# A router's second exponential made from a tanh, and the last router's first exponential moved ahead of its mixture's gelus

## What was changed

Only the routers of the second layer (mixtures 2 and 3) are touched, in three ways. The second exponential is no longer an Exp: ScalarE takes t = tanh(x/2), and VectorE makes exp(x) = (1+t)/(1-t) of it in four operations ahead of the gates. The step is no longer among those for which `load_table` is called. For mixture 3 alone, `router_exp.3` moves on ScalarE from behind `hidden.49` to ahead of `hidden.44`, and `logits.3` moves on TensorE from behind `up.45` to ahead of `up.44`. `top_exp` keeps its two places, behind `hidden.32` and `take_values.15` and behind `hidden.50`.

```diff
 # "tensor" list
-        turn_hid.3 up.44 up.45 logits.3 turn_values.22 up.46 up.47 up.48 up.49 up.50 up.51 down.44 down.45 up.52 up.53
+        turn_hid.3 logits.3 up.44 up.45
+        turn_values.22 up.46 up.47 up.48 up.49 up.50 up.51 down.44 down.45 up.52 up.53 down.46 down.47 up.54 values.23
 # "scalar" list
-        take_values.22 take_hid.3 hidden.44 hidden.45 hidden.46 hidden.47 hidden.48 hidden.49 router_exp.3 hidden.50
-        top_exp.3 hidden.51 hidden.52 take_values.23 hidden.53 hidden.54 hidden.55 hidden.56 take_gates.3 hidden.57
+        take_values.22 take_hid.3 router_exp.3 hidden.44
+        hidden.45 hidden.46 hidden.47 hidden.48 hidden.49 hidden.50 top_exp.3 hidden.51 hidden.52 take_values.23
...
+            def top_tanh(i):
+
+                act.wait_ge(top_centred.sem, top_centred.at(i, 1))
+                act.activation(eprob[:, :, :], logit[:, :, :], ACT.Tanh, scale=0.5).then_inc(top_exps_done.sem, 1)
+
             def function_of(what, i):
 
-                if what in ("exp", "router_exp", "top_exp", "tanh"):
+                if what in ("exp", "router_exp", "tanh"):
                     return ACT.Exp
                 if what == "hidden" and layer_of(i // 2 // E) == 1:
                     return ACT.Gelu
...
                 elif what == "top_exp":
-                    centre_exp(top_centred, top_exps_done, i - B, eprob)
+                    top_tanh(i - B)
...
                     v.wait_ge(top_exps_done.sem, top_exps_done.at(f - B, 1))
+                    later(v.tensor_scalar(logit[:, :, :], eprob[:, :, :], -1.0, 1.0, ALU.mult, ALU.add))
+                    link(v.tensor_scalar(eprob[:, :, :], eprob[:, :, :], 1.0, None, ALU.add))
+                    link(v.reciprocal(logit[:, :, :], logit[:, :, :]))
+                    link(v.tensor_tensor(eprob[:, :, :], eprob[:, :, :], logit[:, :, :], ALU.mult))
                     link(v.tensor_tensor(g, eprob[:, :, :], sel[:, :, :], ALU.mult))
```

More of the change, by code:

```diff
@@ L115 @@
-        down.46 down.47 up.54 values.23 up.55 down.48 down.49 up.56 down.50 down.51 down.52 down.53 down.54 down.55
-        turn_gates.3 up.57 b2.3 up.58 down.56 up.59 down.57 up.60 up.61 up.62 up.63 turn_values.23 down.58 down.59
-        down.60 down.61 down.62 down.63 turn_ao.5 o.5
+        values.1 turn_max.4 up.5 mix.1 scores.10 down.0 q.2 subtract.4 scores.11 down.1 down.2 up.6 turn_max.5
+        scores.12 up.7 scores.13 turn_hid.1 down.3 q.3 down.4 down.5 down.6 down.7 turn_max.6 spread.8 up.8 subtract.5
@@ new lines @@
+        spread.9 turn_values.1 up.9 spread.10 scores.14 subtract.6 scores.15 spread.11 up.10 down.8 down.9 scores.16
+        turn_max.7 scores.17 k.3 up.11 turn_max.8 subtract.7 values.2 spread.12 scores.18 turn_values.2 values.3
+        subtract.8 scores.19 turn_values.3 spread.13 scores.20 scores.21 turn_ao.0 turn_max.9 down.10 spread.14
+        down.11 turn_max.10 up.12 o.0 subtract.9 up.13 spread.15 subtract.10 scores.22 scores.23 scores.24
+        turn_gates.0 turn_max.11 up.14 b2.0 down.12 subtract.11 down.13 up.15 scores.25 scores.26 scores.27
@@ new lines @@
+        turn_max.12 up.16 down.14 down.15 subtract.12 turn_max.13 up.17 logits.1 values.4 up.18 subtract.13 scores.28
+        turn_x.2 turn_values.4 scores.29 qk.2 up.19 scores.30 scores.31 up.20 turn_max.14 qk.3 values.5 up.21
+        turn_max.15 values.6 subtract.14 turn_values.5 up.22 v.2 turn_values.6 subtract.15 up.23 v.3 most.0 most.1
+        values.7 down.16 down.17 most.2 most.3 turn_gates.1 up.24 down.18 down.19 most.4 most.5 up.25 down.20 down.21
+        up.26 most.6 most.7 down.22 down.23 down.24 most.8 down.25 most.9 turn_most.2 up.27 most.10 b2.1 up.28 most.11
@@ new lines @@
+        score.0 up.29 down.26 most.12 most.13 up.30 turn_values.7 down.27 score.1 up.31 most.14 most.15 values.8
+        turn_ao.1 down.28 down.29 o.1 score.2 score.3 down.30 turn_most.3 down.31 score.4 score.5 turn_values.8
+        values.9 score.6 score.7 values.10 turn_x.3 turn_values.9 score.8 score.9 values.11 v.4 turn_values.10 fill.2
+        turn_values.11 values.12 turn_ao.2 score.10 score.11 turn_values.12 o.2 fill.1 score.12 qk.4 score.13
+        values.13 score.14 score.15 turn_hid.2 values.14 turn_values.13 logits.2 turn_values.14 up.32 v.5 values.15
@@ new lines @@
+        fill.4 up.33 turn_values.15 qk.5 fill.5 most.16 most.17 up.34 down.32 most.18 turn_ao.3 up.35 o.3 most.19
+        down.33 most.20 most.21 up.36 down.34 most.22 down.35 up.37 most.23 turn_gates.2 up.38 most.24 most.25 b2.2
+        up.39 down.36 most.26 most.27 down.37 up.40 down.38 most.28 most.29 up.41 turn_most.4 down.39 up.42 most.30
+        most.31 down.40 up.43 score.16 down.41 down.42 turn_most.5 score.17 down.43 score.18 score.19 values.16
+        score.20 score.21 turn_values.16 values.17 score.22 score.23 values.18 turn_values.17 score.24 score.25
@@ new lines @@
+        turn_values.18 values.19 score.26 score.27 turn_values.19 values.20 turn_ao.4 score.28 score.29 o.4
+        turn_values.20 values.21 score.30 score.31 turn_values.21 values.22 turn_hid.3 logits.3 up.44 up.45
+        turn_values.22 up.46 up.47 up.48 up.49 up.50 up.51 down.44 down.45 up.52 up.53 down.46 down.47 up.54 values.23
+        up.55 down.48 down.49 up.56 down.50 down.51 down.52 down.53 down.54 down.55 turn_gates.3 up.57 b2.3 up.58
+        down.56 up.59 down.57 up.60 up.61 up.62 up.63 turn_values.23 down.58 down.59 down.60 down.61 down.62 down.63
@@ L118 @@
+        turn_ao.5 o.5
     """,
@@ L124 @@
         take_values.2 take_values.3 exp.8 take_ao.0 hidden.12 tanh.12 exp.9 hidden.13 exp.10 tanh.13 take_gates.0
[L125 to L133, removed]
@@ L134 @@
-        take_most.5 exp.33 exp.34 exp.35 take_values.16 exp.36 exp.37 take_values.17 exp.38 exp.39 take_values.18 exp.40
-        exp.41 take_values.19 exp.42 exp.43 take_ao.4 take_values.20 exp.44 exp.45 take_values.21 exp.46 exp.47
-        take_values.22 take_hid.3 hidden.44 hidden.45 hidden.46 hidden.47 hidden.48 hidden.49 router_exp.3 hidden.50
-        top_exp.3 hidden.51 hidden.52 take_values.23 hidden.53 hidden.54 hidden.55 hidden.56 take_gates.3 hidden.57
-        hidden.58 hidden.59 hidden.60 hidden.61 hidden.62 hidden.63 take_ao.5
+        hidden.14 tanh.14 exp.11 hidden.15 tanh.15 hidden.16 tanh.16 hidden.17 tanh.17 router_exp.1 exp.12
@@ new lines @@
+        take_values.4 exp.13 hidden.18 take_x.2 tanh.18 high.2 hidden.19 tanh.19 hidden.20 tanh.20 high.3
+        take_values.5 hidden.21 tanh.21 take_values.6 exp.14 hidden.22 take_v.2 tanh.22 exp.15 hidden.23 tanh.23
+        take_values.7 take_gates.1 hidden.24 tanh.24 hidden.25 tanh.25 hidden.26 tanh.26 take_most.2 hidden.27 tanh.27
+        hidden.28 tanh.28 exp.16 hidden.29 tanh.29 hidden.30 tanh.30 exp.17 hidden.31 tanh.31 take_values.8 take_ao.1
+        exp.18 exp.19 take_most.3 exp.20 exp.21 take_values.9 exp.22 exp.23 take_values.10 take_x.3 exp.24
@@ new lines @@
+        take_values.11 exp.25 take_v.4 take_values.12 take_ao.2 exp.26 exp.27 exp.28 high.4 exp.29 take_values.13
+        exp.30 take_hid.2 take_values.14 exp.31 router_exp.2 hidden.32 take_values.15 top_exp.2 hidden.33 high.5
+        hidden.34 take_ao.3 hidden.35 hidden.36 hidden.37 take_gates.2 hidden.38 hidden.39 hidden.40 hidden.41
+        take_most.4 hidden.42 hidden.43 exp.32 take_most.5 exp.33 exp.34 exp.35 take_values.16 exp.36 exp.37
+        take_values.17 exp.38 exp.39 take_values.18 exp.40 exp.41 take_values.19 exp.42 exp.43 take_ao.4
@@ L139 @@
+        take_values.20 exp.44 exp.45 take_values.21 exp.46 exp.47 take_values.22 take_hid.3 router_exp.3 hidden.44
+        hidden.45 hidden.46 hidden.47 hidden.48 hidden.49 hidden.50 top_exp.3 hidden.51 hidden.52 take_values.23
+        hidden.53 hidden.54 hidden.55 hidden.56 take_gates.3 hidden.57 hidden.58 hidden.59 hidden.60 hidden.61
+        hidden.62 hidden.63 take_ao.5
     """,
```

## The computation

```python
out1 = _layernorm(x + attn_out, ln1_g, ln1_b)
router_probs = jax.nn.softmax(out1 @ Wr, axis=-1)
top_g, top_i = jax.lax.top_k(router_probs, 2)
top_g = jax.nn.softmax(top_g, axis=-1)
acc = jnp.zeros_like(out1)
for e in range(E):                      # E = 8
    sel = top_i == e
    msk = jnp.any(sel, axis=-1)[..., None].astype(out1.dtype)
    h = jax.nn.gelu(out1 * msk @ We1[e] + be1[e], approximate=False)
    o = h @ We2[e] + be2[e]
    gate = jnp.sum(top_g * sel.astype(top_g.dtype), axis=-1, keepdims=True)
    acc = acc + o * gate
return _layernorm(out1 + acc, ln2_g, ln2_b)
```

## The kernel as it stood

| what | before |
|---|---|
| median time of 3 runs | 279.8 us (279.67 to 281.43) |
| span of the profiled execution, slowest core | 277.7 us |
| spans of the 8 cores | 273.8 to 277.7 us |
| TensorE (PE) busy | 258.2 us, 93% |
| VectorE (DVE) busy | 188.6 us, 68% |
| ScalarE (ACT) busy | 158.3 us, 57% |
| GpSimd (POOL) busy | 62.2 us, 22% |
| mean granted TensorE clock, core 3 | 0.982 |

### Its profile

The page is one execution under the profiler, slowest core; times in us unless marked ns, Lnnn a source line. Parts: engine busy times, 40 slices in busy tenths (PEclk is TensorE's granted clock), DMA queues, the critical chain, the costliest instruction groups (busy, mean ns, idle before and its releaser), DMA issues.

```text
span 277.7 us, 6304 instructions; the slowest of 8 cores (273.8 to 277.7 us)
## 1 busy us (share of the span) xinstructions
PE 258.2 (93%) x2387; PEld 217.2 (78%) x2387; DVE 188.6 (68%) x474; ACT 158.3 (57%) x309; POOL 62.2 (22%) x70
## 2 busy tenths in 40 slices
PE   5696989999999989899999999999999999999992
PEld 4475878988988889768887876778788777989992
DVE  2589988997877668698999954468887213164224
ACT  2230358463652664668337767994234999993440
POOL 6384153441543323341000001310000003001000
PEclk9889799999999999999999999999999999999997
DMA  4999797000000000056100000243300000000000
GB/s 98 226 274 269 177 292 235 1 4 1 0 2 2 0 2 0 2 167 175 40 2 19 2 19 2 78 117 99 90 4 20 21 2 2 2 0 20 2 0 19
DMA packets 15117, 17.28 MB, mean 62 GB/s; under 512 B 2080, under 2 KB 10672, under 8 KB 15088
## 3 DMA queue, kind: packets, MB, share of 16 engines
q1 hardware_dynamic: 14288, 16.50, 21.5%
q10 hardware_dynamic: 800, 0.39, 0.5%
HBM read 14.00 MB, written 2.36 MB: 59 GB/s over the span
## 4 chain that ended last, share of the span: by engine, by line
PE 76%; DVE 10%; ACT 4%; DMA 3%; issue 3%; POOL 2%; ACTq 1%; DVEq 0%; POOLq 0%
PE up_bank L1074 13%; PE down_bank L1093 10%; PE value_bank L1093 9%; PE score L1074 6%; PE value_bank L992 5%; PE score L925 5%; PE small L857 3%; PE score L1026 3%; DMA wv<-in_L_attn_Wv 3%; PE score L1040 3%; PE value_bank L985 2%; PE score L912 2%; DVE pm L1285 2%; PE small L849 2%; PE score L966 2%
## 5 line engine op out<-in xcount | busy, mean ns | idle before, releaser
L602 ACT ACTIVATE probs<-score 128x1024 f32<-128x1024 f32 x48 | 47.8, 1025 | 15.8 <-PE score L966 11.6
L1074 PE MATMUL up_bank<-hidT,w 128*128 128x256 f32 x176 | 46.9, 389 | 1.2 <-ACT half_up L577 0.8
L724 POOL TENSOR_TENSOR rstd<-ve,half 128x2 f32<-128x2 f32 x12 | 8.6, 720 | 147.5 <-DVE ve L1225 147.4
L577 ACT ACTIVATE half_up<-up_bank,half_b 128x256 f32<-128x256 f32 x64 | 27.0, 476 | 24.2 <-PE up_bank L1074 21.9
L1325 DVE TENSOR_REDUCE most<-score 128x4 f32<-128x1024 f32 x32 | 38.1, 1222 | 3.7 <-PE score L1026 2.3
L1074 PEld LDWEIGHTS up_bank<-hidT,w 128*128 128x128 f32 x176 | 30.2, 190 | 6.8 <-ACT half_up L577 2.2
L1093 PE MATMUL down_bank<-w,hT 128*128 128x128 f32 x256 | 32.9, 277 | 0.0
L1093 PE MATMUL value_bank<-w,hT 128*128 128x128 f32 x256 | 32.8, 277 | 0.0
L1093 PEld LDWEIGHTS down_bank<-w,hT 128*128 128x128 f32 x256 | 31.1, 192 | 1.5 <-issue 0.2
L1093 PEld LDWEIGHTS value_bank<-w,hT 128*128 128x128 f32 x256 | 30.9, 192 | 1.1
L1406 DVE SCALAR_TENSOR_TENSOR hT<-tanh_up,half_up 128x512 f32<-128x512 f32 x32 | 22.7, 715 | 3.8 <-ACT tanh_up L585 2.9
(11 more groups left out here) (173 smaller groups left out, 412.1 us busy)
## 6 DMA issues: line engine op xcount, KB each, us to landing
w<-in_L_ffn_w SPq DMA_DIRECT2D x2, 1024.0 KB, 11.1
w<-in_L_ffn_We SPq DMA_DIRECT2D x2, 1024.0 KB, 11.2
by_head<-halves SPq DMA_DIRECT2D x8, 256.0 KB, 2.6
ks<-by_head SPq DMA_DIRECT2D x12, 128.0 KB, 2.8
qs<-by_head SPq DMA_DIRECT2D x12, 128.0 KB, 2.9
qs<-mostT SPq DMA_DIRECT2D x4, 128.0 KB, 2.7
rows<-in_rows SPq DMA_DIRECT2D x1, 448.0 KB, 5.2
rows<-in_rows SPq DMA_DIRECT2D x1, 320.0 KB, 8.1
```

Of the source, the lines that this page charges most:

```text
L577: last = act.activation(half_up[:, i % 2, ft % 2, :], src, ACT.Identity, scale=0.5, bias=half_b1[:, at])
L602: act.activation(probs[:, x % KEPT, :], src[:, :], ACT.Exp, scale=SCALE).then_inc(probs_ready.sem, 1)
L1074: last = pe.matmul(hidden_bank(i)[:, (ft % 2) * L:(ft % 2 + 1) * L], w1[:, layer_of(f), e, ft * P:(ft + 1) * P], hidT[:, f % B, :], start= ...
```

## Forecast, written ahead of the run

TensorE was taken to bound the kernel where the change acts. Terms +0.7 (wait for the copy), +0.1 (VectorE) and 0 (table loads) gave +0.8, with +0.6 taken as likeliest: 280.4 us, range 279.4 to 281.4.

## Measured

About level: a run takes 0.48% more time than it did.

| | before | after |
|---|---|---|
| median time | 279.74 us (21 runs) | 281.02 us (21 runs) |
| ratio to before | | 1.0048, interval 1.0025 to 1.0072 |
| span of the profiled execution, slowest core | 277.7 us (core 3) | 279.2 us (core 6) |
| ScalarE busy | 158.3 us, 309 instructions | 149.3 us, 297 instructions |
| VectorE busy | 188.6 us, 474 instructions | 189.3 us, 482 instructions |

The kernel became slower by about 1.3 us (0.48%; by its interval 0.7 to 2.0 us). ScalarE has 9 us less to do, and none of it arrived in the time. A few runs of each set (one of the 21 after) show one die at a lower granted clock and take 5% or more longer; the ratios and their intervals leave them out. The places are compared inside the trace, stretch by stretch.

What follows compares the result with a forecast made beforehand.

Steps and rivals of the forecast that it cites:

- Six table loads fewer are worth nothing, since TensorE never waited for them: ScalarE, around the second exponentials and the last first exponential: about 9 us go if tanh shares gelu's table, counted as 0.
- TensorE stands idle from 234.12 to about 234.8 us, +0.7 us: Last router's product on TensorE, moved ahead of up.44 and up.45: waits uncovered for the activations' copy, +0.7 us on the path.
- Four more VectorE operations per router cost +0.1 us in the third mixture and nothing in the fourth: VectorE ahead of the gates: 0.8 us added per router; slack of 0.76 us leaves +0.1 in the third mixture, 0 in the fourth.
- Take +0.6 of the sum of +0.8, since later waits take up part of a delay: Whole kernel: terms sum to +0.8 us, +0.6 taken as likeliest because later waits partly take up a delay.
- Late gelus cause no further wait: Last mixture: ScalarE's gelus start about 1.3 us later, first pair done near 238.4, before up.48 needs it near 238.8; no wait.

## Afterwards

### Why the prediction was right within its range, and where it fell short

**The main cause.** The last router's product on TensorE reads the activations that TensorE has just turned (transposed) and ScalarE then copies. It was moved from behind two groups of `up` matmuls, which belong to the mixture before and don't need that copy, to directly behind the turn. TensorE, which decides the time there, now waits for the copy and then restarts. From the turn to the first `down` matmul it takes 8.77 us in place of 7.69 us, on all eight cores. With only the product and the first exponential moved, and the second exponential as before, it takes 8.77 us; with the tanh alone it takes 7.69 us and the kernel's time is 1.001 of before. So the moves cost 1.08 us and the tanh route 0.03 us, of a measured 1.3 us (0.7 to 2.0).

**"Six table loads fewer are worth nothing, since TensorE never waited for them": right.** Six table loads and six dummies went, and ScalarE is busy 149.3 in place of 158.3 us. With the tanh alone, four loads and their dummies went, 6.1 us of ScalarE, and TensorE became no faster, neither from the third router to the last turn nor behind it. The gelus had ended before TensorE asked for them, even with the loads between them.

**"TensorE stands idle from 234.12 to about 234.8 us, +0.7 us": right in kind, too small, and the larger of the two steps that failed.** The stretch grew by 1.08 us. The rows of TensorE show where, read from start to start, since a matmul's listed time overlaps the next one's. The last row of each list is the weight load (PEld) of the product. Before, core 3:

```profile
233.68 0.44 PE L849 MATMUL small<-eye,acc 128*128 128x128 f32 x2 [0.35 <-DVE acc L1232]
233.95 1.89 PE L1074 MATMUL score<-hidT,w 128*128 128x256 f32 x8
235.68 0.51 PE L857 MATMUL small<-rw,hidT 128*128 128x8 f32 x4
236.04 0.31 PE L1004 MATMUL down_bank<-eye,pv 128*128 128x128 f32 x1
236.19 5.34 PE L1074 MATMUL score<-hidT,w 128*128 128x256 f32 x24
...
235.47 0.63 PEld L857 LDWEIGHTS small<-rw,hidT 128*128 128x128 f32 x4
```

After, core 6:

```profile
234.12 0.44 PE L856 MATMUL small<-eye,acc 128*128 128x128 f32 x2 [0.35 <-DVE acc L1239]
235.34 0.58 PE L864 MATMUL small<-rw,hidT 128*128 128x8 f32 x4 [0.79 <-ACTq L539]
235.78 1.97 PE L1081 MATMUL score<-hidT,w 128*128 128x256 f32 x8
237.59 0.27 PE L1011 MATMUL down_bank<-eye,pv 128*128 128x128 f32 x1
237.70 5.35 PE L1081 MATMUL score<-hidT,w 128*128 128x256 f32 x24
...
235.31 0.52 PEld L864 LDWEIGHTS small<-rw,hidT 128*128 128x128 f32 x4 [1.00 <-ACT hidT L536]
```

| from start to start | before | after |
|---|---|---|
| turn to the next matmul | 0.27 | 1.22 |
| product to the next matmul | 0.36 | 0.44 |
| eight `up` matmuls to the next matmul | 1.73 | 1.81 |
| small turn ahead of `up.46`, to `up.46` | 0.15 | 0.11 |

So the wait itself costs 0.95 us, and starting again 0.08 + 0.08 - 0.04. The forecast was short in three places. It counted from the end of the turn at 234.12 us, but before the next matmul had started at 233.95, 0.17 us earlier, under the turn's last one. It let TensorE go on 0.07 us after the copy's end, and it took 235.34 - (234.59 + 0.56) = 0.19 us. And it had nothing for what follows a wait, 0.12 us. Before, the first weights of the product were loaded 0.21 us ahead of it, under the matmuls that ran before. After, the copied tile `hidT` is itself what is loaded as weights, so that load couldn't start before the copy ended, and it stands 0.03 us ahead. The Trainium skill, "TensorE: Matmul & The Clock Gate", section "Step-by-step: what each phase is for", says that TensorE can pull a weight load ahead of matmuls in flight; the first list agrees (0.21 us ahead), and the second shows a case where nothing is in flight.

**"Four more VectorE operations per router cost +0.1 us in the third mixture and nothing in the fourth": right, 0.03 and 0.** The idle time of 0.77 us ahead of the first reduction took up the 0.78 us of new operations. In the fourth mixture, where the gates are needed much later, they cost nothing, as foreseen.

**"Take +0.6 of the sum of +0.8, since later waits take up part of a delay": this step failed.** There was no later wait to take it up. From the turn to the last turn of all it is 38.03 us before and 39.11 after: the 1.08 us arrive whole, since from 234 to 272 us TensorE had been busy 37.94 of 38.00 us. The sum should have been taken as it stood, and against the 1.11 us of the trace it would still have been 0.3 us short. The forecast was 280.4 us, 0.6 above the 279.8 known then; measured were 281.02 and 1.3 more than before. Both misses pointed the same way, too fast, and the time still lies inside the range of 279.4 to 281.4, near its upper end.

**"Late gelus cause no further wait": right, but only narrowly, and thanks to the other delay.** After the change the first pair of gelus ends at 238.17 + 0.82 = 238.99 us, which with the 0.14 us until TensorE starts again makes 239.13, and the first `up` step that needs it would start at 237.70 + 1.73 = 239.43: 0.3 us of slack. With the whole change but the product in its old place, behind two `up` groups, the kernel took 1.0091 of before, by 1.49 us of delay at that step. With one `up` group ahead of the product, the wait for the copy shrank from 0.95 to 0.09 us, but 0.57 us of delay came up at that step instead and the stretch was 8.55 us. There the pair of gelus ended 4.88 us after the turn, where the forecast made for that kernel had 4.62 and left out the 0.14 us behind it, and so came to 7.9 to 8.0 us for the stretch. So with the exponential ahead of the gelus no place of the product that was tried is free: the gelus then hang on copy, product, two VectorE operations, exponential and table load in a row.

### What to carry to other kernels

A step that reads what was just produced wants independent work between the two on the engine that sets the time. If it is moved up to relieve an engine that isn't waited for, that cover is lost: here 9 us saved on ScalarE bought nothing, and an idle time that the trace lists as 0.79 us cost 1.08. Such cover has to be work that doesn't need the awaited data itself; here it was the last two experts of the mixture before.
Before moving a small operation ahead of a long run of others, follow everything that will then hang on it (here a table load and the first gelu), and look at where the engine that sets the time first asks for the run's output.
In these traces a delay on an engine without gaps arrived whole; discount it only where a row shows an idle time behind it.

### What the runs showed of the hardware

- A wait of TensorE cost more than the idle time listed for it. Listed are 0.79 us; from start to start it cost 0.95, since without the wait the next matmul starts under the last one's listed time, and another 0.12 us went into the steps behind it. Where the same product stood between two groups of `up` and waited only 0.09 us, it also took 237.66 - 237.22 = 0.44 us in place of 0.36, and the group behind it 0.94 in place of 0.87, so this part doesn't grow with the wait. Behind the waits of 0.57 and 1.49 us for the gelus, 16 `up` matmuls took 3.53 us in place of 2 x 1.73 = 3.46. What makes these 0.07 to 0.08 us was not tried.
- A tanh between gelus needed no table load: in the traces with the tanh it runs 0.2 to 0.3 us and the next gelu starts 0.1 us after it. The row of ScalarE after the change shows it at 243.16 us.
- Four VectorE operations on 128x16 values, of which the last two need what stands before them, took 0.78 us, although they hold only 16 values in each partition. From start to start it is 0.08 us where the next needs nothing of the one before, and 0.20, 0.29 (the reciprocal) and 0.21 us where it does.
- A difference of 0.03 us between kernels shows in such a trace, since a stretch of 52.6 us agrees within 0.03 us over the cores and those of 7.7 and 38.0 us within 0.02, while the times of whole runs scatter by 1 us and more with the start of the kernel (`up.32` begins 176.8 to 183.1 us after the first instruction).
